# Wide-head attention: column scores from fp32 queries and keys on 64 rows per head, row maxima from float32r copies

### What does this kernel compute?

```python
def _moe_attn(x, Wq, Wk, Wv, Wo, Wsel_v, Wsel_o):
    q = _rope(jnp.einsum('bsd,hdp->bhsp', x, Wq))
    k = _rope(jnp.einsum('bsd,hdp->bhsp', x, Wk))
    gv = _gate(x, Wsel_v)
    v = jnp.einsum('bsd,bhse,hedp->bhsp', x, gv, Wv)
    att = jax.nn.softmax(jnp.einsum('bhsp,bhtp->bhst', q, k) / np.sqrt(P), axis=-1)
    o = jnp.einsum('bhst,bhtp->bhsp', att, v)
    go = _gate(x, Wsel_o)
    return jnp.einsum('bhsp,bhse,hepd->bsd', o, go, Wo)
...
src = _ln(src + _moe_attn(src, ...), ln1_g, ln1_b)
src = _ln(src + relu(src @ W1 + b1) @ W2 + b2, ln2_g, ln2_b)
```

### Which lines change?

Turned queries and keys stay in fp32 in one tile `QK` (three pairs deep), head h on partitions 64h to 64h+63. One ScalarE pass for each side writes a copy of type float32r (`QKR`, two pairs deep). A `row` step is now two float32r matmuls on 64 rows, one a head, in place of four bf16 ones on 128 rows. A `col` step is two fp32 matmuls on 64 rows in place of six bf16 ones on 128 rows; the two that add the maxima stay. The five split steps a side, the stacking DMAs, and the spill of the normalised input to DRAM (and its reload) are gone; `TA` is half as large. The order of the other steps stays, but for where `qk` of the second side and the rounding stand in a pair's turns.

```diff
--- before.py
+++ after.py
...
@@ -841,14 +842,14 @@
         self.lnp, self.b1 = sb("lnp", [128, 5, 128]), sb("b1", [128, 4])
         self.WQ, self.WV = sb("WQ", [128, 2, 128]), sb("WV", [128, 1024])
         self.WO = [sb(f"WO{u}", [128, 8, 128]) for u in range(2)]
-        A, B = ([sb(f"{x}{u}", [128, k, 2, L], BF16) for u in range(2)] for x, k in (("A", 3), ("B", 2)))
+        self.QK, self.QKR = sb("QK", [128, 3, 2, L]), sb("QKR", [128, 2, 2, L], F32R)
         self.M3 = [sb(f"M3{u}", [128, L], BF16) for u in range(2)]
         self.ones, self.onesb = sb("ones", [128, 64]), sb("onesb", [128, 128], BF16)
         self.V = [sb(f"V{u}", [128, 2, NT, 64]) for u in range(2)]
         self.GS = [sb(f"GS{u}", [128, L], BF16) for u in range(2)]
         self.GV = sb("GV", [128, 8, NT, 16])
         self.XN = sb("XN", [128, NT, 128])
-        self.OUTT, self.TA = [sb("OUTT", [128, L])], sb("TA", [128, 2, L])
+        self.OUTT, self.TA = [sb("OUTT", [128, L])], sb("TA", [128, L])[:, :]
         self.OR = [sb(f"OR{u}", [128, 2, 512]) for u in range(2)]
         self.OT = [sb(f"OT{u}", [128, 512]) for u in range(2)]
         OG = sb("OG", [128, 2, 2, 512])
@@ -864,28 +865,17 @@
         self.P = [self.TMP[:, u * 1024:(u + 1) * 1024] for u in range(4)]
         dram = lambda name, shape, dt: nc.dram_tensor(name, shape, dt, kind="Internal").ap()
         self.gv_d = dram("s_gv", (128, 8, 128), F32)
-        self.xn_d = dram("s_xn", (128, L), F32)
         self.gt_d = dram("s_gt", (3, 128, L), BF16)
         self.HF = self.GV[:, :, :, :].rearrange("p j t e -> p (j t e)").rearrange("p (f n) -> p f n", f=4)
         self.HF2 = self.TG[:, 0:2, :].rearrange("p a (f n) -> p (a f) n", n=256)
         self.WF1, self.WF2 = self.CS[:, 0, 0:512], self.CS[:, 0, 512:L].rearrange("p (f n) -> p f n", f=4)
         self.SG = self.OUTT[0]
         self.WT0 = self.WO[1][:, 0:2, :]
-        two = lambda x: x.rearrange("p (h n) -> p h n", h=2)
-        inY, inXN = flat(c.Y[:, :, :]).bitcast(BF16), flat(self.XN[:, :, :]).bitcast(BF16)
-        late = [two(inY[:, 2 * L * i:2 * L * (i + 1)]) for i in range(4)]
-        self.QA, self.KA, self.KB = ([*(A[u][:, i, :, :] for u in range(2)), late[i]] for i in range(3))
-        self.QB = [*(B[u][:, 0, :, :] for u in range(2)), late[3]]
-        self.KC = [*(B[u][:, 1, :, :] for u in range(2)), two(inXN)]
         tile = lambda u: flat(c.Y[:, u * NT:(u + 1) * NT, :])
         self.Y0, self.Y1, self.RT = tile(0), tile(1), self.TG[:, 0:2, :].rearrange("p a n -> p (a n)")
         self.CSN = tile(2), tile(3)
-        parts = A[0][:, :, :, :].rearrange("p a h n -> p (a h) n")[:, 0:3, :]
+        parts = self.QK[:, 0, :, :].rearrange("p a n -> p (a n)").bitcast(BF16)[:, 0:3 * L].rearrange("p (a n) -> p a n", a=3)
         self.DF, self.DR, self.DP = (self.RT, self.PA[0][:, :]), (self.Y0, self.PA[1][:, :]), (self.GT, parts)
-        SP = c.XTB[:, L:2 * L].bitcast(BF16)
-        self.S = [SP[:, 0:L], SP[:, L:2 * L], sb("S2", [128, L], BF16)[:, :]]
-        V2 = self.VP.bitcast(BF16)
-        self.S_second = [V2[:, 0:L], V2[:, L:2 * L], c.shared[:, 3200:3200 + L // 2].bitcast(BF16)]
         self.f = flat(self.XN[:, :, :])
         self.RG = self.TT[:, 0:512]
         self.steps = self.order()
...
@@ -915,21 +905,18 @@
             pass
         out.extend([("consts", 0), ("rows", 0)])
         self.qk_first(0)
-        first, second = ([(kind, 0, 0, side) for kind in self.SPLIT] for side in range(2))
-        out.extend(first[0:2])
         self.qk_first(1)
-        out.extend(first[2:] + second)
+        out.extend([("round", 0, 0, 0), ("round", 0, 0, 1)])
         out.append(("gate", 0, 0))
         self.qk(1, 0)
         tops = [[("top_a", 0, 0, 0)], [("top_b", 0, 0, 0)], [("top_c", 0, 0, 0)],
                 [("top_d", 0, 0, 0), ("gv_store", 0), ("gates_of", 0, 0), ("gates_first", 0)]]
-        split = [(kind, 0, 1, side) for side in range(2) for kind in self.SPLIT]
         for i in range(16):
             next(rows)
             if i % 3 == 1 and tops:
                 out.extend(tops.pop(0))
-            if i % 2 == 1 and 3 <= i < 13:
-                out.append(split.pop(0))
+            if i == 6:
+                out.append(("round", 0, 1, 0))
             if i == 13:
                 self.qk(1, 1)
         out.extend(self.due)
@@ -937,8 +924,7 @@
         v0 = self.v(0)
         for t in range(4):
             next(v0)
-            out.append(split.pop(0))
-        out.append(split.pop(0))
+        out.append(("round", 0, 1, 1))
         vs = chain(v0, vs)
         for _ in range(self.LEAD):
             next(rows)
...
@@ -1001,15 +985,16 @@
         next(vs, None)
         if m < 2 or 4 <= m < 6:
             next(vs, None)
-        self.split_steps(m // 8 + 2, 3 * d + 2)
+        if d in (2, 4) and m // 8 + 2 < 8:
+            out.append(("round", 0, m // 8 + 2, d // 2 - 1))
+        if d == 2 and m // 8 + 2 < 8:
+            self.qk(m // 8 + 2, 1)
         if due(self.SUMS):
             out.append(("recip", *self.of_half(h), x))
 
     def norm_pieces(self, kind, b):
         for k in (kind, kind + "_root", kind + "_scale", kind + "_out"):
             self.out.append((k, b))
-            if k == "norm_out":
-                self.out.append(("spill", b))
             yield
 
     def gate_pieces(self, b, r):
@@ -1038,26 +1023,10 @@
             if side == 1 and k + 1 < 8:
                 self.out.append(("weights_q", *self.pair(k + 1)))
 
-    SPLIT = ("sp_hi", "sp_r1", "sp_mid", "sp_r2", "sp_lo")
-
     def qk_first(self, side):
         self.out.extend([("qk", 0, 0, side), ("qk2", 0, 0, side)])
         if side == 1:
             self.out.append(("weights_q", 0, 1))
-
-    def splits(self, k, side):
-        if k < 8:
-            self.out.extend((kind, 0, k, side) for kind in self.SPLIT)
-
-    def split_steps(self, k, at):
-        first, second = 3, 10
-        if k < 8:
-            if first <= at < first + 5:
-                self.out.append((self.SPLIT[at - first], 0, k, 0))
-            if at == first + 5:
-                self.qk(k, 1)
-            if second + 1 <= at < second + 6:
-                self.out.append((self.SPLIT[at - second - 1], 0, k, 1))
 
     def v(self, k):
 
...
@@ -1184,7 +1145,7 @@
                 sp.wait_ge(self.raw_done, k - 2)
                 sp.wait_ge(self.rope_done, k - 1)
                 for q, o in ((0, 16), (16, -16), (64, 16), (80, -16)):
-                    sp.dma_start(self.TA[q:q + 16, 1, :], self.YV[q + o:q + o + 16, :]).then_inc(self.swap_in, 16)
+                    sp.dma_start(self.TA[q:q + 16, :], self.YV[q + o:q + o + 16, :]).then_inc(self.swap_in, 16)
             elif kind == "max_t":
                 j, k = step[2], self.turns(*step[1:])
                 if k > 1:
@@ -1234,35 +1195,8 @@
                 sp.wait_ge((self.d_hi, self.d_mid, self.d_lo)[part], side + 1)
                 store_part(sp, c, 0, side, part, self.DP[side][:, part, :], L)
 
-    def stacked(self, k):
-
-        return 16 * (12 * (k // 2) + 4 * (k % 2))
-
-    def stack(self, sp, step):
-
-        j, side, k, late = step[2], step[3], self.n(*step), step[0] == "sp_lo"
-        sp.wait_ge(self.cast_done, 3 * k - (not late))
-        if late and j == 2 and side == 1:
-            sp.wait_ge(self.spill_out, 16)
-            self.r.filled(sp, ("rows", 0))
-        elif not late and j > 2:
-            self.r.filled(sp, ("col", 0, j - 3, 1, 7))
-        if k > 1:
-            sp.wait_ge(*((self.late_in, 64 * (k - 1)) if late else (self.stack_in, self.stacked(k - 1))))
-        u, done = j % 3, self.late_in if late else self.stack_in
-        if late:
-            tiles = ((self.KC, 2, 0),) if side else ((self.QB, 0, 2),)
-        else:
-            tiles = ((self.KA, 0, 1), (self.KB, 1, 0)) if side else ((self.QA, 0, 1),)
-        for dst, home, other in tiles:
-            for h in range(2):
-                mine, away = slice(64 * h, 64 * h + 64), slice(64 - 64 * h, 128 - 64 * h)
-                sp.dma_start(dst[u][mine, h, :], self.split(k)[home][mine, :]).then_inc(done, 16)
-                sp.dma_start(dst[u][away, h, :], self.split(k)[other][mine, :]).then_inc(done, 16)
-
-    def split(self, k):
-
-        return self.S_second if k == 2 else self.S
+    def head(self, j, side, h):
+        return self.QK[64 * h:64 * h + 64, j % 3, side, :]
 
     def stripe(self, side, g):
         return (self.Y1, self.Y0)[side][:, 512 * g:512 * g + 512].bitcast(BF16)[0:96, :]
@@ -1341,27 +1275,25 @@
                                     start=True, stop=True)
                 ins.then_inc(*r.fill(step))
             elif kind == "row":
-                t, q, u = step[3], step[4], j % 3
-                pe.wait_ge(self.stack_in, self.stacked(2 * (j + 1)))
+                t, q = step[3], step[4]
+                pe.wait_ge(self.round_done, 2 * (j + 1))
                 r.empty(pe, step)
                 for h in range(2):
-                    for K in (self.KA, self.KB):
```

(80 more changed lines are left out.)

### What does the profiler show before the change?

How to read it: one execution, slowest core, us unless ns; L and a number is a source line. 1 busy time by engine, 2 the same in 40 slices (tenths; PEclk the granted TensorE clock), 3 DMA queues, 4 the chain that set the end, 5 groups by cost and what they waited for, 6 DMA issues and landing times.

```text
span 1696.2 us, 18099 instructions; the slowest of 8 cores (1674.8 to 1696.2 us)
## 1 busy us (share of the span) xinstructions
PE 1413.6 (83%) x5658; PEld 558.6 (33%) x5658; DVE 1111.5 (66%) x1477; ACT 678.8 (40%) x1063; POOL 588.1 (35%) x347
## 2 busy tenths in 40 slices
PE   4778787545788999999999999999438997499779
PEld 1223233221323333333333333333313442222256
DVE  1788889748787777677676766867448761396012
ACT  5576665231323323223232322241414666237623
POOL 1566667611274544554443643463030000000000
PEclk9899999976899999999999999999769999679879
DMA  3566766441212312213031221010063000500000
GB/s 107 104 132 136 136 143 146 128 103 47 46 47 53 92 38 47 63 33 76 21 77 32 49 62 58 1 36 19 1 161 123 2 2 3 112 1 1 1 1 7
DMA packets 60892, 103.73 MB, mean 61 GB/s; under 512 B 12800, under 2 KB 19592, under 8 KB 60264
## 3 DMA queue, kind: packets, MB, share of 16 engines
q1 hardware_dynamic: 60800, 102.57, 25.4%
HBM read 68.99 MB, written 8.65 MB: 46 GB/s over the span
## 4 chain that ended last, share of the span: by engine, by line
PE 60%; DVE 14%; issue 8%; ACT 4%; DMA 2%; POOL 2%; SPq 2%; DVEq 0%; POOLq 0%; ACTq 0%
PE ps L1363 9%; PE ps L1381 6%; PE ps L1408 6%; PE ps L1349 6%; PE ps L1340 5%; PE ps L2373 5%; PE ps L2345 4%; PE ps L2326 4%; DVE ps L689 2%; PE ps L1367 2%; PE ps L2686 2%; DVE n_MX L2507 2%; PE ps L2695 2%; PE ps L1333 2%; DVE s_MX L1721 1%
## 5 line engine op out<-in xcount | busy, mean ns | idle before, releaser
L1954 POOL TENSOR_TENSOR s_PA<-s_PA,shared 128x1024 f32<-128x1024 f32 x96 | 233.9, 2436 | 110.9 <-ACT shared L1540 104.0
L1540 ACT ACTIVATE shared<-ps 128x1024 f32<-128x1024 f32 x128 | 131.1, 1025 | 272.7 <-PE ps L1367 269.3
L2507 DVE TENSOR_REDUCE n_MX<-ps 128x1 f32<-128x512 f32 (+1 forms) x320 | 172.9, 601 | 68.3 <-PE ps L2326 49.3
L1721 DVE TENSOR_REDUCE s_MX<-ps 128x2 f32<-128x1024 f32 x128 | 150.6, 1217 | 52.5 <-PE ps L1349 52.4
L747 POOL TENSOR_TENSOR m_PR<-m_HH,m_CS 128x512 f32<-128x512 f32 x128 | 160.8, 1268 | 64.0 <-issue 27.8
L2442 ACT ACTIVATE n_P<-ps 128x512 f32<-128x512 f32 (+2 forms) x320 | 148.3, 536 | 66.5 <-PE ps L2348 43.8
L518 PE MATMUL ps<-m_PR,ident 128*128 128x512 f32 x256 | 140.2, 635 | 18.0 <-POOL m_PR L747 17.5
L1349 PE MATMUL ps<-s_A 128*128 128x512 bf16 x384 | 103.1, 418 | 40.0 <-DMA s_A<-XTB 22.9
L1713 DVE TENSOR_TENSOR XTB<-ps,s_GVJ 128x1024 f32<-128x1024 f32 x64 | 78.2, 1222 | 82.5 <-PE ps L1340 80.8
L1408 PE MATMUL ps<-s_OG,s_WO 128*128 128x512 f32 x256 | 126.5, 616 | 0.7 <-DVE s_OUTT L1765 0.5
L1381 PE MATMUL ps<-shared,s_V 128*64 128x512 f32 x512 | 124.1, 605 | 0.0
(11 more groups left out here) (370 smaller groups left out, 2267.7 us busy)
## 6 DMA issues: line engine op xcount, KB each, us to landing
m_CS<-m_rows_c SPq DMA_DIRECT2D x128, 256.0 KB, 4.8
s_A<-XTB SPq DMA_DIRECT2D x72, 128.0 KB, 2.3
m_BS<-m_rows_c SPq DMA_DIRECT2D x20, 256.0 KB, 7.2
s_WV<-in_s_v SPq DMA_DIRECT2D x8, 512.0 KB, 4.1
s_WO<-in_s_o SPq DMA_DIRECT2D x8, 512.0 KB, 4.1
g_w<-in_g_w SPq DMA_DIRECT2D x2, 2048.0 KB
s_TA<-XTB SPq DMA_DIRECT2D x56, 64.0 KB, 2.3
Y<-XTB SPq DMA_DIRECT2D x28, 128.0 KB, 2.3
```

The lines of the kernel that those rows point to most:

```text
L1721: v.tensor_reduce(self.MX[:, q, :, t], ps.rearrange("p (h n) -> p h n", h=2), AX.X, ALU.max, negate=True).then_inc(*r.take(step))
L1954: g.tensor_tensor(PA, PA, P, ALU.add).then_inc(self.add_done, 1)
L2507: v.tensor_reduce(self.MX[:, q, hh, hp, t:t + 1], r.ap((*step, hh))[:, 0:width], AX.X, ALU.max).then_inc(*r.take((*step, hh)))
```

### What were the times without the change?

| | |
|---|---|
| time, median of 3 runs | 1699.16 us (1696.01 to 1708.43) |
| the profiled execution | span 1696.2 us, on the slowest core (the others 1674.8 and up) |
| TensorE (PE) busy | 1413.6 us, 83% |
| TensorE weight loads (PEld) | 558.6 us, 33% |
| VectorE (DVE) busy | 1111.5 us, 66% |
| ScalarE (ACT) busy | 678.8 us, 40% |
| GpSimd (POOL) busy | 588.1 us, 35% |

### Faster or slower?

The kernel now needs 6.7% less time.

| | before | after |
|---|---|---|
| time, median | 1697.59 us | 1592.3 us |
| ratio, 95% interval | | 0.9335 (0.9281 to 0.9388) |
| span of the profiled execution | 1696.2 us | 1585.2 us (the other cores 1575.3 and up) |
| PE / PEld busy | 1413.6 / 558.6 us | 1285.7 / 524.5 us |
| DVE / ACT / POOL busy | 1111.5 / 678.8 / 588.1 us | 1059.7 / 643.7 / 583.6 us |

The median of 1592.3 us counts two executions of four in which half of the chip ran slower at a lower clock; the ratio, 0.9335 or about 1,585 us, is of the other two (1586.98 and 1584.2 us).

A forecast was written before the change was run, and what follows sets the result against it. The prediction took TensorE's time per step to bound the main loop: 1,699 us less 128 for score matmuls, less 12 for splits, plus 32 for PSUM waits gave 1,591 us, range 1,550 to 1,650.

The forecast's parts named there:

- What bounds the loop: Main loop, about 515 to 1,200 us: TensorE busy without a break, VectorE at 71%, others under 50%; TensorE's time per step counts.
- The price of a column step: Column steps: two fp32 score matmuls side by side take 0.94 us instead of six bf16 at 1.43, saving about 0.48.
- The price of a row step: Row steps: two float32r matmuls take 0.40 to 0.45 us against 0.95 for four bf16, saving about 0.52.
- The count of steps: Score matmuls: savings counted over 128 steps of each kind, 64 turns with two row and two column steps, 128 us.
- What is given back: Three shared PSUM buffers: shorter scores give exponential and reductions less cover, costing 0.5 us a turn, 32 us.
- The gone splits: Splits and their transfers: subtractions off the path in the loop, about 11 of 32 ahead of it count; 12 us saved.

### Why was the prediction right, and which of its terms were not?

**What bounds the loop.** The prediction took TensorE for the only limit of the main loop, and the gain for its time on score matmuls. That is the main cause. The loop, counted from the first `bcast` matmul to the last, took 618.1 us before and 547.8 after. With the splits gone but all score matmuls bf16 on 128 rows it took 618.9 us, as in the kernel before. A plain turn of it (without the extra steps, such as `qk`, that some turns have) took 11.00 us before and 10.99 with those bf16 matmuls; it took 10.00 with the column steps alone changed, 10.44 with the row steps alone changed, and 9.45 with both, so the two savings of 0.99 and 0.55 us add up. Over the span the change brought 111 us: 78 through the matmuls (71 in the loop, 7 ahead of it) and 32 through the splits that are gone with their transfers and the spill, all 32 of them ahead of the loop. These are the slowest cores; the middle of all eight gives 9 in place of the 7, and 29 in place of the 32. (The prediction read the other engines as under 50%; GpSimd stood at 50.1% in one stretch. Nothing hangs on it.)

**The price of a column step.** 0.48 us was to be saved by two fp32 matmuls side by side on 64 rows each in place of six bf16 ones. Measured: two column steps took 3.15 us with bf16 and 2.07 with fp32, 0.54 us a step. The matmuls themselves account for 0.42 (from the first one to the maxima 1.39 us with bf16, 0.97 with fp32). The prediction took its prices from the busy time of the records, 0.24 and 0.94 us a matmul, where successive ones start 0.22 and 0.86 us apart. The passage from the maxima to the next column step gives another 0.11 (0.32 us into bf16 on 128 rows, 0.21 into fp32 on 64), which it had at nothing. The passage into the first column step of a turn takes back 0.08 us (1.80 against 1.72).

That the two heads run side by side was shown by putting both on rows 0 to 63: a step then took 2.25 us in place of 1.18, and the time was 1716.37 us (one execution), with a loop of 655.5 us, above the kernel before. The Trainium skill's page "TensorE: Matmul & The Clock Gate", section "Why this matters for your kernels", says that a matmul on few rows takes as long as one on 128 and that the gain lies in tiles running together. This run agrees: one after the other, the fp32 matmuls on 64 rows started 0.86 us apart, as those on 128 rows do.

**The price of a row step.** 0.52 us was to be saved, by a pair of float32r matmuls at 0.40 to 0.45 us. Measured: two steps took 1.84 us with bf16 on 128 rows and 0.91 with float32r, 0.46 us a step. A pair alone takes 0.42 us: with the column steps still bf16, the second pair of a turn started that long after the first (810.47 and 810.90). With the change it starts after 0.49, and then 0.14 us behind the end of the turn's first exponential (805.94), as `bcast` starts 0.14 us behind the end of the second (807.02 and 807.16). So it too seems to wait for a PSUM buffer; no run tested this. A term is missing as well: the passage from the maxima to the first row matmul fell from 0.31 us to 0.03. With it a turn's two row steps are worth (0.31 + 1.84) - (0.03 + 0.91) = 1.21 us, 0.60 a step, before any wait of `bcast`.

The reason was right only in part. The prediction thought of a pair that shares the array. With both float32r matmuls on the same 64 rows they started 0.23 us apart, hardly slower than bf16 ones on 128 rows (0.22), so most of the saving is that two such matmuls stand in place of four. The pairing is worth the rest: a turn's four matmuls were busy for 1.28 us unpaired and 0.99 paired. The wait of `bcast`, 0.29 and 0.57 us, covered that difference, a plain turn took 9.45 us in both, and the time did not change measurably (ratio 0.9397, 0.9326 to 0.9468, against 0.9335, 0.9281 to 0.9388). What sets the 0.42 us of a pair is open: its two weight loads of 0.18 us would fill 0.37 of it, but that was only argued.

**The count of steps was the error in the largest term.** The prediction took all 128 row and 128 column steps, 128 us. The loop holds 108 column and 88 row steps (432 records of four, 177 of two, in its trace); the others stand ahead of it, where their saving was worth about 7 us and not the 29 that these prices give. 108 x 0.54 + 88 x 0.46 = 99 us, and TensorE's busy time in the loop fell by as much, from 612.2 us with the bf16 matmuls (splits gone) to 513.5. The agreement to the microsecond is chance: the passages add to this sum and take from it.

**What is given back.** 32 us were taken for waits on the shared PSUM buffers. In the loop TensorE's idle time rose from 3.6 us in the kernel before (7.8 with the bf16 matmuls and the splits gone) to 34.5 us, 27 to 31 more, of which 24.6 are `bcast` waiting for the second exponential of the turn, 0.55 us on average:

```profile
PE ps L1330 <- ACT shared L1465: 24.6, 45, 0.6
```

This is a line of the waits of TensorE in the kernel after (us in total, times, longest); the kernel before has none like it. With the values ahead of `bcast` the wait was gone, a plain turn took 8.80 us in place of 9.45, and the loop 524.9 in place of 547.8 (ratio 0.9232 against 0.9335). The row steps cause the wait together with the order: with bf16 rows (0.92 us a step) it was gone too, with bf16 columns it stayed, at 0.74 us.

**The gone splits were the other mis-sized term.** 12 us were taken, 32 measured (29 by the middle of the cores). The prediction counted VectorE's subtractions; the chain of waits of the kernel before shows what else stood in a row ahead of the first row step:

```profile
359.71 1.23 DVE XTB L1698
360.96 1.06 ACT s_S L1520
362.02 0.96 ACT XTB L1514
363.07 1.24 DVE XTB L1694
364.33 1.07 ACT XTB L1517
365.41 0.46 SPq L1260
...
369.04 0.58 SPq L1260
369.66 2.33 DMA s_A<-XTB
...
372.04 3.17 PE ps L1349 x7
```

Subtraction, cast, cast, subtraction, cast, then 4.2 us in which seven of eight transfers are issued one after the other, and 2.3 us from there to the landing of the last. From the first `qk` matmul to the first row step 26.1 us passed before and 14.1 after; 12 us are gained at this place alone. The other 20 lie between it and the loop; which waits they are was not followed.

**Why the total was met.** The matmuls' net gain was 18 us smaller than forecast (78 for 128 - 32 = 96), the gain ahead of the loop 20 us larger (32 for 12). The forecast of 1,591 us against 1592.3 (about 1,585 by the ratio) owes its closeness to two errors that cancel; its range and its mechanism did not need them.

### What carries over to other kernels?

Multiply a saving only by the repetitions that stand where the engine is the limit; those in the run-up count by what else is waiting there. Where a change shortens the work of the bounding engine, look at which buffer the next step takes and who empties it, and put work that needs no buffer (here the value matmuls) between: it shortened the loop by another 23 us (547.8 to 524.9) for a change of order. Split steps that are free in a full loop can be long in its run-up, where cast, subtraction, issue and landing stand one behind the other.

### What did the runs show of the hardware?

- Two fp32 matmuls of 512 columns on 64 rows each, side by side, with the two that add the maxima: 1.18 us. The same in one place: 2.25 us.
- float32r, 512 columns: 0.42 us for the two of a row step side by side on 64 rows each, 0.46 with the wait in between, against 0.92 for four bf16 matmuls on 128 rows; in one place successive starts were 0.23 us apart, so about 0.47 for two.
- Behind two bf16 matmuls on 64 rows, bf16 ones on 128 rows started after 0.31 us, fp32 ones on 64 rows after 0.21. With one type throughout, bf16 matmuls on 128 rows started 0.22 us apart, and the ones on 64 or 48 rows 0.31 us behind the last of them. The Trainium skill's page "TensorEngine Tiling (Array Packing)", section "Tiling Modes", says that a change of tiling mode drains TensorE; the 0.1 us agrees with that.
